# Layer norms of a vision tower: the mean from pair sums made by VectorE, and ScalarE's root placed ahead of the next squares

### What is the reference?

```python
def _layernorm(x, axis=-1, eps=1e-05):
    m = jnp.mean(x, axis=axis, keepdims=True)
    v = jnp.var(x, axis=axis, keepdims=True)
    return (x - m) / jnp.sqrt(v + eps)
...
    h = h + _L0_attn_ref(_layernorm(h, axis=-1), ...)
    h = h + _L0_ffn_ref(_layernorm(h, axis=-1), ...)
    h = h + _L1_attn_ref(_layernorm(h, axis=-1), ...)
...
    h = h + _L3_ffn_ref(_layernorm(h, axis=-1), ...)
```

### Which lines change?

VectorE adds the two feature halves of each source tile into a new buffer `XA` (128x416 a tile), and PE forms the mean by one matmul instead of two; a new semaphore `paired` orders them. VectorE makes the pair sums of tiles 0 and 1 first, and those of tiles 2 to 4 ahead of the subtraction of the tile two earlier. In ScalarE's list the root of tile t-1 now stands ahead of the squares of tile t.

```diff
@@ -87,6 +87,7 @@
     with ExitStack() as st:
         def sb(name, shape):
             return st.enter_context(nc.sbuf_tensor(f"{name}_{k.norms}", shape, f32))
+        XA = sb("ln_pair_sums", [128, NF, FT])
         XC = sb("ln_centred", [128, NF, KC, FT])
         SQ = sb("ln_squares", [128, 2, KC, FT])
         SD = sb("ln_std", [128, 2, Q])
@@ -104,12 +105,10 @@
         @block.tensor
         def _(pe):
             def mean(t):
+                pe.wait_ge(k.paired, t + 1)
                 if t >= 2:
                     pe.wait_ge(k.centred, t - 1)
-                for c in range(KC):
-                    mm = nc.tensor.matmul(sums[t % 2][:, 0:FT], k.MEAN[:, :], src[:, c, cols[t]],
-                                          start=(c == 0), stop=(c == KC - 1))
-                mm.then_inc(k.summed, 1)
+                nc.tensor.matmul(sums[t % 2][:, 0:FT], k.MEAN[:, :], XA[:, t], start=True, stop=True).then_inc(k.summed, 1)
 
             mean(0)
             for t in range(NF + 1):
@@ -149,17 +148,17 @@
 
             nc.scalar.activation(ROOT[:, :], k.EPS[:, 0:1], ACT.Sqrt)
             for t in range(NF + 2):
-                if t < NF:
-                    act.wait_ge(k.centred, t + 1)
-                    if t >= 2:
-                        act.wait_ge(k.varied, t - 1)
-                    nc.scalar.activation(SQ[:, t % 2], XC[:, t], ACT.Square).then_inc(k.squared, 1)
                 if 1 <= t <= NF:
                     u = t - 1
                     act.wait_ge(k.varied, u + 1)
                     if u >= 2:
                         act.wait_ge(k.inverted, u - 1)
                     nc.scalar.activation(SD[:, u % 2], variance[u % 2][:, 0:Q], ACT.Sqrt, scale=scale, bias=eps).then_inc(k.rooted, 1)
+                if t < NF:
+                    act.wait_ge(k.centred, t + 1)
+                    if t >= 2:
+                        act.wait_ge(k.varied, t - 1)
+                    nc.scalar.activation(SQ[:, t % 2], XC[:, t], ACT.Square).then_inc(k.squared, 1)
                 if 2 <= t < ON_POOL + 2:
                     u = t - 2
                     act.wait_ge(k.spread, u + 1)
@@ -182,7 +181,14 @@
 
         @block.vector
         def _(dve):
+            def pair(t):
+                nc.vector.tensor_tensor(XA[:, t], src[:, 0, cols[t]], src[:, 1, cols[t]], ALU.add).then_inc(k.paired, 1)
+
+            pair(0)
+            pair(1)
             for t in range(NF + 1):
+                if t + 2 < NF:
+                    pair(t + 2)
                 if t < NF:
                     dve.wait_ge(k.summed, t + 1)
                     nc.vector.tensor_tensor(XC[:, t], src[:, :, cols[t]],
```

More of the change, by code:

```diff
@@ L2444 @@
              "expert_w0 expert_w1 expert_w2 row_tile0 row_tile1 row_tile2 row_out0 row_out1 row_out2 "
-             "v_rounded v_split relued proj_moved proj_clipped marked inverse rows_kept "
+             "v_rounded v_split relued proj_moved proj_clipped paired marked inverse rows_kept "
              "returned0 returned1 returned2 returned3 returned4").split()
@@ L2533, in tower @@
          k.row_tile0, k.row_tile1, k.row_tile2, k.row_out0, k.row_out1, k.row_out2,
-         k.v_rounded, k.v_split, k.relued, k.proj_moved, k.proj_clipped, k.marked, k.inverse, k.rows_kept,
+         k.v_rounded, k.v_split, k.relued, k.proj_moved, k.proj_clipped, k.paired, k.marked, k.inverse, k.rows_kept,
          k.returned0, k.returned1, k.returned2, k.returned3, k.returned4) = steps_own = [sem(n) for n in STEP_SEMS]
```

### What does the profiler show before the change?

The page is one execution under the profiler, slowest core; times in us unless marked ns, Lnnn a source line. Parts: engine busy times, 40 slices in busy tenths (PEclk is TensorE's granted clock), DMA queues, the critical chain, the costliest instruction groups (busy, mean ns, idle before and its releaser), DMA issues. The chain is left out here.

```text
span 2676.4 us, 47970 instructions
## 1 busy us (share of the span) xinstructions
PE 2238.7 (84%) x18928; PEld 1680.4 (63%) x18928; DVE 1623.3 (61%) x3046; ACT 1249.4 (47%) x2342; POOL 695.1 (26%) x549
## 2 busy tenths in 40 slices
PE   8899999778889999968997677776798996998565
PEld 6677777644378888758887355555575444776453
DVE  1676776549756665652222389999585835996301
ACT  2666666534355554422222278887344203554212
POOL 0666675410000000012332011101000004885242
PEclk9999999789999999879999698988698997998787
DMA  6000000063000000046886100000230000000344
GB/s 210 1 1 1 1 1 1 1 176 101 1 1 1 2 1 2 1 151 236 294 302 225 39 1 17 9 17 10 65 83 1 4 1 1 2 2 1 108 142 129
DMA packets 56378, 157.00 MB, mean 59 GB/s; under 512 B 9066, under 2 KB 36204, under 8 KB 50268
## 3 DMA queue, kind: packets, MB, share of 16 engines
q1 hardware_dynamic: 49244, 135.05, 15.4%
q0 software_dynamic: 6912, 18.88, 2.2%
HBM read 120.78 MB, written 33.13 MB: 58 GB/s over the span
## 5 line engine op out<-in xcount | busy, mean ns | idle before, releaser
L179 POOL TENSOR_TENSOR normed_x<-ln_centred,ln_rstd 128x832 f32<-128x832 f32 x27 | 53.3, 1974 | 1064.7 <-ACT ln_rstd L168 1064.7
L299 PE MATMUL banks<-normed_x,weights_a 128*128 128x260 f32 x768 | 209.4, 399 | 5.8 <-PEq L202 5.8
L1895 ACT ACTIVATE w_inner<-w_inner 128x1040 f32<-128x1040 f32 (+31 forms) x256 | 207.2, 868 | 8.0 <-DVE w_inner L1973 4.2
L380 PE MATMUL banks<-normed_x,weights_a 128*128 128x260 f32 x768 | 205.2, 415 | 2.4 <-PEq L202 2.4
L1786 PE MATMUL banks<-w_inner,attn_logit_weights 128*32 128x260 f32 (+25 forms) x2048 | 129.3, 384 | 62.7 <-ACT w_inner L1895 62.6
L1968 DVE SCALAR_TENSOR_TENSOR w_inner<-w_as,pos_term,w_bs 128x520 f32<-128x520 f32 (+31 forms) x256 | 157.9, 624 | 32.7 <-ACT w_bs L1865 20.3
L380 PEld LDWEIGHTS banks<-normed_x,weights_a 128*128 128x128 f32 x768 | 148.7, 203 | 27.8 <-issue 2.5
L1595 DVE TENSOR_TENSOR tile_buffers<-tile_act,banks 128x128 f32<-128x128 f32 x160 | 46.1, 288 | 197.8 <-ACT tile_act L1443 197.8
L1786 PEld LDWEIGHTS banks<-w_inner,attn_logit_weights 128*32 128x32 f32 x2048 | 93.5, 124 | 90.8 <-ACT w_inner L1895 78.9
L299 PEld LDWEIGHTS banks<-normed_x,weights_a 128*128 128x128 f32 x768 | 133.7, 193 | 22.6 <-issue 6.0
L1371 PE MATMUL banks<-tile_buffers,weights_b 128*128 128x128 f32 (+1 forms) x952 | 141.9, 301 | 1.3 <-issue 1.3
(11 more groups left out here) (367 smaller groups left out, 5521.6 us busy)
## 6 DMA issues: line engine op xcount, KB each, us to landing
weights_b<-in_experts SPq DMA_DIRECT2D x27, 1536.0 KB, 6.3
weights_third<-in_experts SPq DMA_DIRECT2D x13, 1536.0 KB, 6.9
skewed_weights<-weights_b SPq DMA_DIRECT2D x8, 1576.2 KB
wo_weights<-skewed_weights SPq DMA_DIRECT2D x32, 264.1 KB
weights_b<-in_experts SPq DMA_DIRECT2D x11, 641.0 KB, 4.7
patches<-in_patches SPq DMA_DIRECT2D x8, 768.0 KB, 10.5
weights_a<-in_attn_wqkv SPq DMA_DIRECT2D x2, 3072.0 KB, 11.9
moe_shared<-expert_rows SPq DMA_DIRECT2D x12, 512.0 KB, 6.4
```

What stands on the lines that cost most here:

```text
L179: nc.gpsimd.tensor_tensor(dst[:, :, cols[t]], XC[:, t], RB[:, t % 2].unsqueeze(1).to_broadcast([128, KC, FT]), ALU.mult).then_inc(k.normed, 1)
L299: mm = nc.tensor.matmul(bank[:, 0:GT], k.WQKV[:, c, at:at + 128], k.XN[:, c, g * GT:(g + 1) * GT], start=(c == 0), stop=(c == KC - 1))
L380: mm = nc.tensor.matmul(lin[n % 2][:, r, 0:GT], k.WQKV[:, c, at:at + 128], k.XN[:, c, g * GT:(g + 1) * GT], start=(c == 0), stop=(c == KC ...
L1895: nc.scalar.activation(inner, inner, ACT.Gelu).then_inc(k.gelu0, 1)
```

### How long did it take before?

| | |
|---|---|
| median of 3 runs | 2675.94 us (2670.32 to 2680.79) |
| profiled execution | 2678.21 us, span 2676.4 us, mean granted TensorE clock 0.901 |
| busy over the span | PE 2238.7 us (84%), VectorE 1623.3 (61%), ScalarE 1249.4 (47%), GpSimd 695.1 (26%) |
| stage of the first layer norm, 55.60 to 73.20 us | 17.6 us: PE 13.82 us busy, VectorE 10.63, ScalarE 8.48, GpSimd 5.93, granted clock 1.00 |
| the work of that stage | first mean matmul at 55.66 us, last product of VectorE (tiles 3 and 4 together 1.95 us) from 71.19 to 73.14 us |
| the next 76.8 us (attention) | PE 68.54 us busy, granted clock 0.93 |

### Faster or slower?

Faster: a run takes 0.76% less time than it did.

The changed kernel took 2653.37 us (median of 11 executions, 2639.36 to 2663.86) against 2672.74 us (11 executions, 2669.00 to 2680.79): a ratio of 0.9924, 95% interval 0.9907 to 0.9941, so it is 0.8% or 20 us faster. The forecast was 2657 us.

The account below looks back on a forecast made before the run. Each norm was taken as bound by a chain through every tile, 2.88 us a tile, which the new order cuts to 2.1. That saves 2.1 us a norm, 19 us over nine, giving 2657 us, range 2646 to 2670.

Parts of the forecast that it names:

- The order of the tiles: First norm, tile by tile: roots move from 60.6, 63.5, 66.4, 69.2, 70.0 to about 59.7, 61.6, 63.9, 65.8, 67.9.
- The pair sum, estimated at 0.5 us: VectorE, each norm: a pair sum put at 596 ns times 416/520; the sums add 2.5 us a norm.
- the end would hang on the last root: End of the first norm: 67.9 + 0.36 + 0.80 + 1.95 = 71.0, against 73.14; before, VectorE had a backlog.
- 2.1 us a norm, 19 us for nine: First norm ends at 71.0 instead of 73.14, 2.1 us gained; others taken to gain the same, nine giving 19 us.
- strongest other way: Stages between norms: PE's clock falls after shorter pauses; one point costs 25 us, ending at 2682 us; chance of slower 0.05.

Follow-up runs that it names:

- first norm alone: Both parts of the change in only the first of the nine norms, against the kernel before: ratio 1.0003 (0.9975 to 1.0032).
- other eight norms alone: Both parts of the change in norms two to nine, the first as before, against the kernel before: ratio 0.9952 (0.9929 to 0.9974).

### Why the forecast of the time was right, and which of its steps was not

**Main cause.** In the kernel before, ScalarE's list held the root of a tile behind the squares of the next, although the root's input was ready: in the first norm the variance was done at 61.99 us and the root started at 63.47.

```profile
61.43 0.56 PE L124 MATMUL banks<-ln_squares,mean_weights 128*32 128x104 f32 x16
...
62.67 0.90 ACT L156 ACTIVATE ln_squares<-ln_centred 128x832 f32<-128x832 f32 x1 [1.75 <-DVE ln_centred L188]
...
63.47 0.33 ACT L162 ACTIVATE ln_std<-banks,small_constants 128x104 f32<-128x104 f32 x1
```

That closed a loop through subtraction, squares, root and reciprocal, and the tiles of a norm followed each other at 2.88 us. The new order opens it, and the pair sums keep the next limit away; the nine norms fell from 172.2 to 160.2 us in the traces, which is 12 of the 20 us measured (ratio 0.9924, interval 0.9907 to 0.9941). The other 8 us lie outside the norms and go with the clock, as told below. The Trainium skill, PSUM — Partial Sum Buffer, "Engine vs sequencer instructions", calls the queues of ScalarE, VectorE and GpSimdE strict FIFO; the traces agree: the second root could start only at 63.47 us, behind squares that began at 62.67, and starts at 61.61 us in the new order.

**Both parts are needed.** With the root moved alone, the subtraction waited 0.98 us for the mean in each of the later tiles, because PE's list for a tile (a mean of 1.67 us, variance, spread) became the limit at 2.71 us a tile; the kernel gained 0.2% (0.998, 0.9964 to 0.9996). With the pair sums alone the loop stayed at 2.88 us, and the kernel was the same (1.0007, 0.9989 to 1.0024). Together the roots of the first norm follow at 2.16 us on average (61.61 to 68.09 us for three tiles).

**The order of the tiles: right.** The forecast had put the roots of the first norm at 59.7, 61.6, 63.9, 65.8 and 67.9 us; they came at 59.80, 61.61, 63.96, 65.98 and 68.09, in a norm that began 0.15 us earlier (55.47 for 55.62 us), so each was 0.2 to 0.3 us late. The pair sum, estimated at 0.5 us, took 0.53. That the end would hang on the last root was right too.

**2.1 us a norm, 19 us for nine: mis-sized; it was 1.3 us a norm, 12 us in all.** The forecast had seen that the first mean would start half a microsecond later with half the work, and gave that no price in clock. In the nine norms PE spent 82 us at the lower of its two clock levels, 1.2 GHz, against 39 before. The seventh norm shows it best. Its mean granted clock was 0.98 or 0.99 in all three traces in which its code was as before or only the roots were moved, and 0.69 in all three in which it had both parts; with them it took 18.2 us and not 17.5. PE's pause ahead of it grew from 2.29 to 2.93 us. These are the first PE work of that norm before,

```profile
2196.68 3.03 PE L110 MATMUL banks<-normed_x,mean_weights 128*128 128x416 f32 x8 [2.29 <-PEq L1226]
```

after the change,

```profile
2176.09 3.14 PE L111 MATMUL banks<-ln_pair_sums,mean_weights 128*128 128x416 f32 x4 [2.93 <-DVE ln_pair_sums L185]
```

and with the first two means taken straight from the source again:

```profile
2184.72 4.72 PE L114 MATMUL banks<-normed_x,mean_weights 128*128 128x416 f32 x8 [2.28 <-PEq L1235]
```

After the change half the work takes as long as all of it did before (3.14 against 3.03 us), since it runs at 1.2 and not 2.4 GHz. The clock fell at about 2175.3 us, 2.2 us after PE's last work, and stayed low to about 2185.6 us, for some ten of the norm's 18 us. With the first two means direct and the rest of the change kept, it fell just after PE had begun and was back after 3.4 us (2184.9 to 2188.3 us); the norms then gave 19.8 us, with 34 us at the lower level in all nine. One of them ran at full clock throughout and took 15.65 us against 17.53 before (clock 0.96): 1.9 us. The whole change itself had no norm at full clock; its first, without the 0.41 us that its end waited for a slow spread, would have taken 15.7 us for 17.5, which is an estimate of 1.8 us. So the schedule was sized nearly rightly for full clock, and the clock took the rest.

The longer pause is not the whole reason. With the pair sums alone the seventh norm began with the same pause and the same first PE work,

```profile
2196.83 3.14 PE L111 MATMUL banks<-ln_pair_sums,mean_weights 128*128 128x416 f32 x4 [2.93 <-DVE ln_pair_sums L185]
```

yet the clock was back after 3.4 us (2196.5 to 2199.9 us) and the norm's mean was 0.87. What makes the low stretch three times as long when the roots are moved as well is not shown.

The forecast also took nine norms for one that ran at full clock, the first, and the text ahead of it said that the last one showed the same durations. Six of the nine before had a granted clock of 0.83 to 0.87 and took 19.4 to 20.8 us, the last one 19.71 against 17.52 us of the first: its tiles follow each other at 2.88 us too, but its first mean ran at the lower level. The Trainium skill, TensorE: Matmul & The Clock Gate, "Part 1: The HAM clock gate", describes a gate that sets the array's clock between two levels by how busy PE has recently been. The traces agree on the two levels: with the whole change the granted clock was 0.50 up to 2185.5 us and 1.00 from 2186 us on.

**The stages between, which had no term in the forecast's sum and were to lose by the clock in its strongest other way: they gave about 8 us.** The total came out near the forecast (19 us) because these 8 us, which nothing in it foresaw, made up for what the norms fell short; that was luck. Two separate comparisons gave 20 and 22 us, with 12.0 and 12.5 in the norms, so the rest is hardly scatter. It goes with the clock. A granted clock c over a span s means a time 2(1-c)s at the lower level. Over 43 executions of the kernel before, mean 511.6 us at that level, an execution grew by 0.43 us for each microsecond more of it (correlation 0.88). Taking off the part inside the norms, read from the trace:

| kernel | lower level inside norms | outside norms | x 0.43, against before | comparison, beyond the norms |
|---|---|---|---|---|
| before | 38.9 | 472.7 | | |
| root moved alone | 28.1 | 484.3 | +5.0 | -5.3 + 9.7 = +4.4 |
| pair sums alone | 58.9 | 480.4 | +3.3 | +1.9 + 1.2 = +3.1 |
| first norm alone | 41.7 | 474.1 | +0.6 | +0.8 + 1.6 = +2.4 |
| other eight norms alone | 80.9 | 454.0 | -8.0 | -12.8 + 10.4 = -2.4 |
| whole change (17 executions) | 81.6 | 453.3 | -8.3 | -20.3 + 12.0 = -8.3 |
| first means direct | 33.5 | 467.5 | -2.2 | -23.8 + 19.8 = -4.0 |

All in us; the last column is the ratio's share of 2669 us less the norms' part, and each ratio's interval is 4 to 8 us to either side. The sign agrees in every row and the size within 2 us in all but one: with the other eight norms alone the clock would have given 8 us and the comparison shows 2.4, still inside its interval. So, by the executions' clocks, PE spent about 19 us less at the lower level outside the norms with the whole change, worth about 8 us: an estimate by the slope. This is a correlation over executions and kernels; no run set the clock by itself.

Why a norm's shape shifts the clock of the stages behind it is not settled, but the traces show that it does. With the granted clock added up over slices of 2 us, the time at the lower level was:

| stage | norm ahead of it unchanged | whole change, two traces |
|---|---|---|
| first attention | 68.2 and 64.8 us | 48.8 and 58.9 us |
| behind the eighth norm | 31.3 and 31.5 us | 27.1 and 27.1 us |
| behind the last norm | 102.4 and 102.4 us | 98.6 and 98.9 us |

The first attention took 477.4 and 474.3 us in the left column and 467.9 and 471.8 us in the right one. The stage behind the eighth norm took 219.0 and 219.2 against 218.3 and 218.3 us; it had 27.3 us at the lower level with the roots moved alone too, but 31.3 with the pair sums alone and 30.3 with the first means direct. In the other stages the scatter between traces was as large as any difference, and the table of kernels takes the time inside the norms from one trace of each.

### What carries over to other kernels?

When an engine's list places an instruction whose input is ready behind one that has yet to wait, exchange the two, and then ask which list becomes the next limit: here neither part alone was worth more than 0.2%, and both together 0.8%. Where PE is the first to work in a stage, look at its clock there when a change lets it start later and with less to do: a start 0.65 us later, with half the work in the first two means, went with 1.2 us more in the seventh norm (18.24 against 16.99 us), at a granted clock of 0.69 against 0.90. Compare the sum of the changed stages with the measured difference before a right total is taken for a right explanation: here 12 us stood in the changed stages and 20 us in the total.

### What did the runs show of the hardware?

- Pauses of PE of two to three microseconds between stages had different outcomes. Ahead of the seventh norm a pause of 2.29 us kept 2.4 GHz in the kernel before. After 2.28 us, with the first means direct, the clock fell all the same for 3.4 us. After 2.93 us it was low for 3.4 us with the pair sums alone and for ten with the whole change. The length of the pause alone does not tell which.
- The clock's course repeats from one execution to the next where the code ahead is the same: the seventh norm had 0.69 in all three traces with both parts, and the first 80 us of the first attention had 10.2 us at the lower level in both traces with the first norm as before.
- A shorter program on PE can run longer at the lower clock: with the pair sums PE had 18 us less busy time in the norms (120.4 against 138.7), and 82 us at the lower level against 39.
- The first attention, with the same instructions throughout, took 468 to 477 us, in step with its granted clock (0.95 to 0.93). Three traces with the first norm changed in the same way still lay 4 us apart (467.9, 471.8 and 471.8 us).
